# Second expert layer: gates made for two tiles side by side, second products of four tiles in a row, a ring of eight gated tiles

### What is the reference?

```python
probs = softmax(flat @ router_w.T, axis=-1)
tp, ti = top_k(probs, 2)
tp = tp / (sum(tp, axis=-1, keepdims=True) + 1e-09)
weights = sum(tp[..., None] * one_hot(ti, 8), axis=1)
out = zeros_like(flat)
for e in range(8):
    hh = silu(flat @ w1[e].T) * (flat @ w3[e].T)
    out = out + weights[:, e:e + 1] * (hh @ w2[e].T)
return x + out
```

### What was edited?

In the second layer the gate weights' three parts stand on rows 0, 16 and 32 and once more on rows 64, 80 and 96, so that each half of TensorE's rows has its own copy. The spreading matmuls of two tiles are then issued together, one on each half, behind the first products of the second tile of the two. The second products are issued in groups: four tiles behind tile 5, four behind tile 9, and the last three behind tile 1 of the next chunk. `gated` has eight buffers. The first layer keeps its order.

```diff
+            G = 32 if layer else 16
+            split(nc.vector, step, at["gate"], g_s[:, :, 0:E], g_s[:, :, G:G + E],
+                  g_s[:, :, 2 * G:2 * G + E], gate[:], g_rest[:])
+            if layer:
+                nc.vector.tensor_copy(g_s[:, :, 96:96 + E], g_s[:, :, 0:E]).then_inc(step, 1)
+            else:
+                dve.wait_ge(step, at["g_lo"])
+                nc.vector.tensor_copy(g_s[:, :, C:C + 2 * G + E], g_s[:, :, 0:2 * G + E]).then_inc(step, 1)
...
-    RG = 4
+    RG = 4 if gelu else 8
...
-    left = [p for p in pairs if p[0] + 3 >= NK]
+    left = [p for p in pairs if p[0] + 3 >= NK] if gelu else pairs[4:]
...
-        loads = [(spread_raw[k * 32:k * 32 + E, 0:hidden], w["spread"]) for k in range(3)]
+        at_rows = [32 * k for k in range(3)] if gelu else [C * r + 16 * k for r in range(2) for k in range(3)]
+        loads = [(spread_raw[k:k + E, 0:hidden], w["spread"]) for k in at_rows]
...
             def spread_gate(n, k):
                 q = n * NK + k
-                need(pe, gated_done, q - 1)
-                nc.tensor.matmul(p_g[q % 2][:], spread[:, k * P:(k + 1) * P], G_all[:, n * CH:(n + 1) * CH],
-                                 start=True, stop=True).then_inc(g_made, 1)
+                if gelu:
+                    need(pe, gated_done, q - 1)
+                    nc.tensor.matmul(p_g[q % 2][:], spread[:, k * P:(k + 1) * P], G_all[:, n * CH:(n + 1) * CH],
+                                     start=True, stop=True).then_inc(g_made, 1)
+                elif q % 2 == 1:
+                    need(pe, gated_done, q - 1)
+                    for r in range(2):
+                        n, k = divmod(q - 1 + r, NK)
+                        nc.tensor.matmul(p_g[r][:], spread[half(r), k * P:(k + 1) * P],
+                                         G_all[half(r), n * CH:(n + 1) * CH], start=True, stop=True).then_inc(g_made, 1)
...
             def chunk(n):
                 rest = list(left) if n > 0 else []
-                if rest and NK % 2:
-                    sums(n - 1, rest.pop(0))
                 for k in range(NK):
                     first(n, k)
                     spread_gate(n, k)
+                    if not gelu:
+                        if k == 1:
+                            for pair in rest:
+                                sums(n - 1, pair)
+                        if k == 2 and n > 0:
+                            turn(n - 1)
+                        if k in (5, 9):
+                            for pair in pairs[(k - 5) // 2:(k - 5) // 2 + 2]:
+                                sums(n, pair)
+                        continue
```

More of the change, by code:

```diff
@@ L2037, in _ @@
             do("gate", tt(gate[:], eq[:], along(rnorm[:]), ALU.mult))
-            split(nc.vector, step, at["gate"], g_s[:, :, 0:E], g_s[:, :, 32:32 + E],
-                  g_s[:, :, 64:64 + E], gate[:], g_rest[:])
-            nc.vector.tensor_copy(g_s[:, :, 96:96 + E], g_s[:, :, 0:E]).then_inc(step, 1)
+            G = 32 if layer else 16
[6 more added lines that the diff above has]
+                nc.vector.tensor_copy(g_s[:, :, C:C + 2 * G + E], g_s[:, :, 0:2 * G + E]).then_inc(step, 1)
             for b in range(0, B, 2):
```

### What did one profiled run look like?

One profiled execution on the slowest core, in us unless ns is written; L12 is line 12 of the kernel. 1 busy time (PEld: TensorE's weight loads), 2 busy tenths in 40 slices (PEclk: granted clock), 3 DMA queues, 4 the chain that ended last, 5 costly groups with the idle time before them and its releaser, 6 DMA issues. The chain is left out here.

```text
span 3021.8 us, 37301 instructions
## 1 busy us (share of the span) xinstructions
PE 2519.3 (83%) x13462; PEld 960.6 (32%) x13462; DVE 2203.2 (73%) x3293; ACT 1349.7 (45%) x2203; POOL 654.0 (22%) x726
## 2 busy tenths in 40 slices
PE   3233999999999999999999659499289996499997
PEld 3221333333333333333333423132133332422222
DVE  7587899999999999999765344665776663266675
ACT  3211565555555555555555334454244444233332
POOL 1176433333333343330000200000222221100000
PEclk9755999999999999999999679699599997599998
DMA  3132111111111111110000000000000000000001
GB/s 112 29 103 87 57 45 55 46 53 45 54 44 53 46 54 46 50 50 1 1 1 1 1 5 1 1 1 1 4 1 2 1 2 1 16 1 1 1 1 29
DMA packets 50450, 83.30 MB, mean 28 GB/s; under 512 B 23216, under 2 KB 33456, under 8 KB 50272
## 3 DMA queue, kind: packets, MB, share of 16 engines
q0 software_dynamic: 24576, 67.14, 7.5%
q1 hardware_dynamic: 25696, 13.83, 1.7%
HBM read 78.11 MB, written 2.10 MB: 27 GB/s over the span
## 5 line engine op out<-in xcount | busy, mean ns | idle before, releaser
L1658 ACT ACTIVATE l0a_ex<-l0a_p_s 128x512 f32<-128x512 f32 x1024 | 555.9, 595 | 594.6 <-PE l0a_p_s L1522 591.5
L1819 DVE TENSOR_REDUCE l0a_down<-l0a_p_m 128x1 f32<-128x1024 f32 x512 | 624.9, 1221 | 137.6 <-PE l0a_p_m L1505 136.9
L1445 POOL DMA_INDIRECT tkd_patch<-pixels,tk_I_all x512 | 507.1, 990 | 714.0 <-DVE tkd_half L1729 572.3
L1534 PE MATMUL l0a_p_z<-l0a_ex,l0a_V_two 128*64 128x512 f32 x2048 | 552.7, 618 | 0.2 <-ACT l0a_ex L1658 0.2
L1522 PE MATMUL l0a_p_s<-l0a_q_full,l0a_K_two 64*128 64x512 f32 x2048 | 527.4, 593 | 10.1 <-ACT l0a_ex L1658 10.1
L994 DVE TENSOR_REDUCE q1a_part<-q1a_p_r 128x4 f32<-128x512 f32 x288 | 180.6, 685 | 90.8 <-PE q1a_p_r L826 72.1
L1505 PE MATMUL l0a_p_m<-l0a_K_bf,l0a_q_bf 64*128 64x512 bf16 x1024 | 202.8, 393 | 25.9 <-DVE l0a_down L1819 25.9
L2183 PE MATMUL m1e_p_a<-m_X_all,m1e_w_in 64*128 64x512 f32 x352 | 199.4, 646 | 16.5 <-DVE m1e_spread L2266 16.0
L2256 ACT ACTIVATE m1e_act_h<-m1e_p_a 128x512 f32<-128x512 f32 x176 | 105.1, 597 | 238.0 <-PE m1e_p_b L2183 238.0
L1522 PEld LDWEIGHTS l0a_p_s<-l0a_q_full,l0a_K_two 64*128 64x128 f32 x2048 | 198.3, 191 | 35.9 <-ACT l0a_ex L1658 20.8
L934 ACT ACTIVATE q1a_ex<-q1a_p_s 128x1024 f32<-128x1024 f32 (+1 forms) x192 | 145.5, 808 | 138.9 <-PE q1a_p_s L873 138.1
(11 more groups left out here) (415 smaller groups left out, 3460.9 us busy)
## 6 DMA issues: line engine op xcount, KB each, us to landing
tks_patch<-patches SPq DMA_DIRECT2D x8, 1024.0 KB, 5.5
tkd_patch<-pixels,tk_I_all POOLq DMA_INDIRECT x512
l0a_q_full<-l0a_shift SPq DMA_DIRECT2D x128, 4.0 KB
out_tokens<-g_hid SPq DMA_DIRECT2D x1, 2048.0 KB, 11.1
m1e_w_in<-w SPq DMA_DIRECT2D x2, 340.0 KB
q1a_Q_all<-q1a_shift SPq DMA_DIRECT2D x32, 4.0 KB
m1e_w<-w SPq DMA_DIRECT2D x1, 320.0 KB
l1a_q_full<-l1a_shift SPq DMA_DIRECT2D x16, 4.0 KB
```

The source lines that it names most:

```text
L1445: nc.gpsimd.indirect_dma_start(out=patch[r][:, n, :], out_offset=None, in_=d["pixels"], in_offset=bass.IndirectOffsetOnAxis(ap=I_all[:, ta ...
L1534: nc.tensor.matmul(p_z[e * C:(e + 1) * C, :], V_two[:, b % 2, t, :], ex[:, (2 * u + e) % RE, :], start=(t == 0), stop=(t == T - 1)).then_i ...
L1658: nc.scalar.activation(ex[:, c % RE], p_s[c % 3][:], ACT.Exp).then_inc(exp_done, 1)
L1819: reduce(down[i % 2][:, t:t + 1], p_m[:], AX.X, ALU.max, negate=True).then_inc(m_taken, 1)
```

### What were the times without the change?

| what | value |
|---|---|
| median of 3 runs | 3016.13 us |
| the profiled execution's own time | 3023.5 us |
| its span | 3021.8 us |
| PE, busy share of the span | 83% |
| DVE, busy share of the span | 73% |
| first products, `p_a` and `p_b`, busy each | 199.4 us |
| gates spread, `p_g`, busy | 68.9 us |
| second products, `p_y`, busy | 103.5 us |
| `up` and `gated` on DVE, busy | 121.0 and 120.8 us |

### Faster or slower?

Run time went up by 1.1%.

The kernel after the change takes 3055.68 us (median of 4 runs, 3040.61 to 3057.51); the kernel before 3019.11 us (median of 4 runs, 3011.26 to 3023.31: the three of above and one more). The ratio is 1.0109 with a 95% interval of 1.0085 to 1.0133: slower by 1.1%. The profiled execution took 3057.51 us (span 3055.8 us), and up to 2600 us the two traces show nearly the same work (TensorE is busy for 2155.74 us before and 2152.59 us after).

The account below looks back on a forecast made before the run. TensorE was taken to bound the second expert layer, with a two-buffer chain close behind. A net loss of 28 us, taken between 36 and 10 with gates saved included, plus 1 or 2 for copy and loads gave 3045 us (3018 to 3062).

Parts of the forecast that it names:

- TensorE bounds the layer, and the gates saved are 88 x 0.32 = 28 us: Second expert layer: TensorE busy all 60 us; removing every second gate saves 28 us if both halves run side by side.
- A chain of 3.20 us on two buffers is a second limit close by: First products to end of gating take 3.20 us; stretches without second products hold 2.44 us of work, so TensorE waits.
- The first gate comes only behind the second tile's first products: In each gate pair: VectorE starts late and does both tiles in a row, 2 x 0.69 us each, lengthening TensorE's wait.
- Playing 22 tiles through: Second layer, step by step with traced durations: about 49 us against 44.5 before, or 36 us more over 8 chunk pairs.
- the discount to 10 us: Second layer: if first products in a row cost 0.9 us instead of 1.06, about 10 us of loss remain.
- The grouped second products lose at most a little at their edges: Second layer's second products: they move, and lose at most a little at the group edges; no size given.
- The ring of eight doesn't loosen: Gated buffers: only p_g, p_a and p_b with two buffers count; eight gated buffers don't ease that limit.
- 1 or 2 us for the larger copy and three more loads: The larger copy of gates and three more loads add 1 or 2 us.
- The way to the other side: Products without tiling changes lose their gaps, stalls shrink below gates saved: about 2998 us; faster by over 0.3% had chance 0.10.

### Why was the prediction right, and where it was off?

**What it said, and the outcome.** It forecast 3045 us (3018 to 3062), slower with a chance of 0.76, because grouped second products leave stretches with too little work for TensorE. The kernel took 3055.68 us, 1.09% more than before (interval 0.85 to 1.33%), and the cause is in the main the one named. The main cause is the grouping of the second products: with these put back to one pair of tiles at a time behind each gate pair, with a ring of four and the gate pairs kept, the layer fell from 387.7 to 354.2 us (before: 358.1) and the time to 3020.86 us, 0.9996 of the kernel before. The grouping costs the layer 22.9 us with the old gates (381.0 against 358.1), 33.5 us with the gate pairs of the change, and 40.7 us with gate pairs issued earlier (366.9 against 326.2). The larger ring counts with the grouping in these three; eleven slots in place of eight made the change's layer 3.9 us shorter, and with the other orders of the gates its share was not measured.

**"TensorE bounds the layer, and the gates saved are 88 x 0.32 = 28 us": right.** By the starts a gate pair occupies 0.34 us (2812.75 to 2813.09) in place of two times 0.32, so 88 x (2 x 0.32 - 0.34) = 26 us are saved: the two halves run side by side. That agrees with the Trainium skill, "TensorEngine Tiling (Array Packing)", Key Properties, by which different tiles of the array can work in parallel. With the gate pairs issued early enough and the second products spread, the whole saving reached the time: a layer of 326.2 us, 31.9 less than before, and 2993.75 us, 0.9887 of before (0.9859 to 0.9916). It is more than 26 us since a gate pair there stands between first products and occupies 0.23 us (88 x (0.64 - 0.23) = 36 us, an estimate). So the gate pair by itself is a gain, and the grouped second products and the late place of the pair turn it into a loss.

**"A chain of 3.20 us on two buffers is a second limit close by": right.** A tile's first products need the tile two before it gated, and 3.20 us pass from a tile's first products over SiLU and VectorE's two products to the end of its gating. With the groups alone and the gates as before, first products two tiles apart start 3.34 us apart in stretches without second products, right behind the gating that they need, while TensorE has 2.76 us of work. Before, one pair of second products in each two tiles brought the work to 3.77 us, and TensorE's first products waited 0.5 us for `gated` in the layer; after the change they wait 63.4 us. The Trainium skill says of a gap that repeats on an engine that should be saturated that there may be too little SBUF or PSUM for the next tile ("Perfetto Trace Analysis", Optimization Strategy). Here this is half the matter: the two buffers of `p_a`, `p_b` and `p_g` are the limit that the gap shows, but with the same two buffers and another order of issue TensorE was busy for 59.00 of 60 us.

**"The first gate comes only behind the second tile's first products": right, but given too little weight.** The prediction built its shortage on the chain of 3.20 us against 2.44 us of work and told the late gates as something that makes the wait longer, most where in every second chunk a group of second products stands between the two tiles of a pair. The trace after the change shows that place: a group from 2789.23 to 2791.09 us, the gates at 2792.06, and VectorE idle for 1.91 us until they come. Two runs show that the late gates are a cause of their own. With the gate pair ahead of the second tile's first products, and the groups kept, the layer fell by 20.8 us to 366.9; 13 us of that are TensorE's waits for `gated` (50.4 us in place of 63.4), and the rest is TensorE's work, which this order makes shorter too. And with one VectorE product of each tile left out, which makes the chain 0.69 us shorter, TensorE still waited 51.7 us for `gated`: there the next first products start 1.30 us after the gate pair, as they do in the change wherever the gates come last (2792.06 to 2793.36). The late gates also explain why undoing the groups alone only returned to the old time: VectorE still waited 47.3 us for gates and TensorE 19.6 us for `gated`, and with the pair moved ahead as well these 19.6 fell to 2.0.

**The size: the layer came out where it was forecast, in part by luck.** Playing 22 tiles through gave 36 us more for the layer, or about 10 if first products in a row cost 0.9 us; 28 was taken between the two without a working of its own, and 29.6 were measured. The 36 us and the 28 us of gates saved stand for 64 us of waits, and TensorE's first products did wait 63.4 us for `gated`. The layer lost less than 36 us since the grouped second products gained, about 6 us by estimate (0.15 us for each four of the 176 tiles, below). First products that follow others did cost less than 1.06 us: 0.96 behind second products and 0.86 in front of the gate pair (2807.15, 2808.11 and 2808.97), where the gate pair now has the first products' own tiling of 64 rows. The Trainium skill says that a change of the tiling mode drains TensorE ("TensorEngine Tiling (Array Packing)", Key Properties); the trace agrees, with up to 0.20 us less for a tile where the changes go. But the wait that followed, 1.14 us, grew by what the products got shorter, since it ends with `gated`, which comes 3.20 us behind the first products' start as before (2807.15 to 2809.66 + 0.69), and not with TensorE. That is why the discount to 10 us was wrong.

**"The grouped second products lose at most a little at their edges": on the safe side.** They gained: 1.87 us for four tiles against 2 x 1.01, and 93.1 us of busy time against 103.5.

**"The ring of eight doesn't loosen" the two-buffer limit: right, and it has a small price.** The first tiles of a chunk take slots that the last three of the chunk before hold until their group is issued; VectorE waits 24.0 us for that. With eleven slots those waits were gone, TensorE's first products still waited 63.5 us for `gated`, and the layer was 3.9 us shorter.

**"1 or 2 us for the larger copy and three more loads": right.** The copy took 0.83 us against 0.28, and TensorE's wait for the loaded and cast spreading rows 17.5 us against 16.0: together 2.05 us, of the 4.1 us by which the layer starts later.

**The way to the other side,** 2998 us with all gaps of the tiling gone, failed for the reason above: the gaps of the tiling went in part, and the waits took their place.

### What carries over to other kernels?

Where an engine is 100% busy, ask how much shorter its work could get before a chain through the other engines and a pair of buffers becomes the limit: here 3.77 us of work for two tiles stood over a chain of 3.20, so at most 0.57 us were there to be saved, and only if the work stayed evenly spread. Grouping work of one kind saves its switches (0.15 us for four tiles here) but takes away what covers the chain between the groups. When two tiles' inputs are made in one step, issue that step as early as its buffers allow: with the second products spread, the gate pair ahead of one tile's first products of 0.9 us, and not behind them, was worth 28 us in a layer of 354.2; 17.6 of them are TensorE's waits for `gated`, and the rest is TensorE's work.

### What did the runs show of the hardware that wasn't expected?

A tile's first products, two halves of the rows side by side, occupy 0.86 us when instructions of the same tiling stand on both sides (2808.11 to 2808.97 in the kernel after), 0.96 us behind second products (2807.15 to 2808.11), and 1.06 us before the change, with another tiling on both sides (2809.93 to 2810.99). A gate pair occupies 0.34 us in front of second products (2812.75 to 2813.09 in the kernel after) and 0.23 us between first products (2802.42 to 2802.65 in the kernel with the pair ahead and the second products a pair of tiles at a time).

At the start of the layer TensorE's clock stands at 1.2 GHz, half of full speed, after its wait for the loads, and it comes back later after the change. By stretches of 5 us of the kernel after:

```profile
2645.00:2650.00 5.00, 1.29 (x4) 0.84 (x6) 1.27 (x3) 0.00 (x0) 0.00 (x0) 0.50 0.16 30
2650.00:2655.00 5.00, 3.61 (x10) 1.15 (x10) 2.17 (x4) 2.37 (x3) 0.00 (x0) 0.50 0.01 3
2655.00:2660.00 5.00, 4.08 (x14) 1.20 (x10) 2.62 (x5) 1.19 (x2) 0.00 (x0) 0.68 0.00 0
```

Before, TensorE was busy for 4.73 us from 2645 to 2650, where the clock was 0.55 on average, and it was 1.00 from 2650 on; after, four tiles ran at the low clock in place of two, and a tile's first products there take 1.70 us (2650.55 to 2652.25) in place of 0.9. That is at most about 2 us of the layer's 29.6, and no run separates it. In the middle of the layer the clock was 1.00 in all kernels, with TensorE busy for 48.8 to 60 of 60 us.
